# Four graph layers on one core: edges in 128 partitions, one-hots from pairs, lists loaded ahead of the keys

## Chip, cores and metric

One core of one Trainium2 chip. The time is the device time of one execution in microseconds; a kernel's time is the median of its runs. Engines are called as in the profile: PE (TensorE), DVE (VectorE), ACT (ScalarE), POOL (GpSimd), SP (SyncE).

## What is computed

Four graph layers over N = 3125 nodes with 64 features and E = 100,000 edges (src, dst), each on the normalised x and added to it:

```python
h = jnp.maximum(_layernorm(x, axis=-1), 0.0)
x = x + _L0_gnn_ref(h, edge_index_t, ...)            # attention, 4 heads, over the edges in both directions
x = x + _L1_gnn_ref(h, edge_attr_64, ..., edge_index) # two rounds: mean over dst of h[src], and of the edges' own 64 numbers
x = x + _L2_gnn_ref(h, src, dst, ...)                # mean over dst of a linear map of h[dst], h[src] - h[dst]
x = x + _L3_gnn_ref(h, edge_index, ...)              # attention, 8 heads, then a two-layer network
```

with, in the first attention,

```python
score = (att * jax.nn.leaky_relu(gl + gr, SLOPE)).sum(-1)   # gl = ngl[src], gr = ngr[dst]
alpha = ex / (denom[src] + 1e-16)
out = jax.ops.segment_sum(gr * alpha[:, :, None], src, num_segments=N)
```

Whatever an edge brings to a node, its value, its weight or a count of one, has to be brought together by node numbers that are only known at run time.

## The kernel before, in words

All engines' programs are written by hand, with semaphores. Nodes are numbered in NC = 25 chunks of 128. A matrix of 3125 x 3125 counts, cut into tiles of 128 x 128, stands for the graph in the second and third layer.

The order of the work:

- **Start.** SP loads the node numbers of all edges (`key_i`, L452 and L453), 800 edges (`EC`) in each of 125 partitions (`EP`), then x and the weights. DVE normalises x, splits each node number into chunk and remainder, ranks the edges by chunk, and so gets for every edge the row at which its record shall stand (`rowidx`, L938).
- **Scatter of the edge records.** 100 slots of eight columns each, in two buffers `recst` in turn (q = 0, 1). For a slot ACT waits until the eight scatters that last read the buffer have landed, issues the load of 125 x 8 rows of 256 B of `edge_attr_64` (L773), and copies the remainders and the row numbers (L774, L775). POOL holds until the load and the two copies are there (`hold`, L653: a wait on the semaphore, and a tiny instruction behind it), and writes eight columns by indirect DMA to `rec` (L659), one row of 72 numbers for each partition.
- **Beside it on DVE**: counts of in- and outgoing edges by one-hots (`degree_ones`, L954, compared in 16 columns, `KP`, at a time; PE adds them up in L1696 to L1698), and three sorts of the edges' keys. The third sort's result is written to memory by SP (L519), from where POOL later gathers the keys tile by tile (`TK`, L688).
- **Between scatter and attention** POOL writes each node's own rows (L677), gathers two columns of them (L681) and the keys (L688). SP loads the lists of the first three blocks (`load_block`, L533 and L534), for which it waits on the dump of the third sort, on the own rows, on all scatters and on the degree counts.
- **First attention**: 56 blocks (NB0), each 32 gathers by POOL (L698) of 128 rows of 256 B by the list `jst`, scores, running maximum and sums on DVE (L1256 to L1336), exponents on ACT. Four list and row buffers let POOL run ahead: block g's gathers wait until DVE has done block g - 3. Beside the blocks, DVE makes two other kinds of one-hots: for *matrix units* (L1284, two of 128 x 1024 a unit, 272 units; PE multiplies them to tiles of the count matrix, L1769, ACT copies them to 16 bits, L805, and stores them), from the keys `SL` and `DL`; and for the *edge records* (L1292, on PE L1777), which SP reads back from `rec`. A unit's one-hots have two buffers (`mones`) and two PSUM banks (`pw`, `pt`), and DVE waits for PE's product of the unit before last.
- **Then** three rounds of sums with the count matrix (L1810 to L1826, and others), the last attention (28 blocks of 32 gathers, again by L698), and the output, 53 rows of which are stored last (L622).

Of the kernel before, what the change touches and what calls it, by code (L numbers as in the profile page):

```python
# [22 lines left out]
P = 128  # L23
# [47 lines left out]
KP = 16  # L71
# [8 lines left out]
def build(nc, t, out):  # L80
# [3 lines left out]
    with ctx:  # L84
# [10 lines left out]
        rec = nc.dram_tensor("rec_dram", (P * NT, REC), F).ap()  # L95
        recv = rec.rearrange("(p t) f -> p t f", p=P)
# [50 lines left out]
        low_i = cols(15, I)  # L147
        iota_i = arena2[:, 2 * NG:2 * NG + P].bitcast(I)
# [110 lines left out]
        ST0 = arena2[:, 1312:1312 + 2 * (D + H0) * RB].rearrange("p (q x) -> p q x", q=2)  # L259
# [41 lines left out]

        class Heads:
# [21 lines left out]
        attr_v = t["edge_attr_64"].rearrange("(p j) d -> p j d", p=EP)  # L324
# [126 lines left out]
        def _(sp):  # L451
            sp.dma_start(key_i[0], t["dst"].rearrange("(p j) -> p j", p=EP)).then_inc(S["keys"], 16)  # L452
            sp.dma_start(key_i[1], t["src"].rearrange("(p j) -> p j", p=EP)).then_inc(S["keys"], 16)  # L453
# [64 lines left out]
            sp.wait_ge(S["sorted"], 3)  # L518
            sp.dma_start(keyd.rearrange("(p x) -> p x", p=P), SBL[l_at]).then_inc(S["lnd"], 16)  # L519
# [4 lines left out]
            for q in range(2):  # L524
                sp.wait_ge(S[f"scat{q}"], SG * 16 * GT)
# [100 lines left out]
        def _(gp):  # L626
# [28 lines left out]
            def scatter_recs(i, q, first):  # L655
                hold(S[f"attr{q}"], (i + 1) * 16, i * 4 + 2 * q + 1)
# [48 lines left out]
            gather(heads0, NB0, tab[0], lambda a: after(gp, S["av"], a.g - 3))  # L705
# [33 lines left out]
        def _(act):  # L739
# [36 lines left out]
            pairs(act, SG, stage)  # L776
# [14 lines left out]
            def weights0(a):  # L791
# [63 lines left out]
        def _(v):  # L855
# [39 lines left out]
            v.wait_ge(S["keys"], 32)  # L895
            for l in range(2):
# [4 lines left out]
                link(V.tensor_copy(bkf[l], key_i[l]))  # L901
            link(V.memset(slot[0], 0.0))
# [27 lines left out]
            for l in range(1):  # L930
# [7 lines left out]
                V.tensor_copy(rowidx[:], slot[l]).then_inc(S["rows"], 1)  # L938
# [4 lines left out]
            V.memset(vdum[:, 0:1], 0.0).then_inc(S["ev"], 1)  # L943

            def degree_ones(i, q, first):
# [188 lines left out]
            for l in range(2):  # L1134
# [3 lines left out]
                link(V.scalar_tensor_tensor(SBL[0][0:EP, 0:EC], idf[l], 4096.0, idf[1 - l], ALU.mult, ALU.add))  # L1138
                fill = SBL[0][:, EC:EC + NC * RK].rearrange("p (c m) -> p c m", m=RK)
# [70 lines left out]
            V.scalar_tensor_tensor(keys, keys, 128.0, lof[1], ALU.mult, ALU.add).then_inc(S["cb"], 1)  # L1210
# [15 lines left out]
            link(V.tensor_scalar(KI2, KI, 127, None, ALU.bitwise_and))  # L1226
            link(V.tensor_copy(SL, KI2))
# [681 lines left out]
```

## Time and profile before

| | us |
|---|---|
| median of 3 runs | 6550.56 (6545.09 to 6551.72) |
| profiled execution | 6552.76, its span 6551.0 |
| POOL busy | 4074.2 (62%) |
| DVE busy | 4597.8 (70%) |
| PE busy | 2702.2 (41%) |
| ACT busy | 1291.8 (20%) |

The busy shares are means over stages. By stage, from the timeline: start to 186, scatter 186 to 1556, own rows and keys to 1641, first attention 1641 to about 4080, sums to about 5100, last attention and output to 6551.

### The profile page before, as it was taken

The numbers are of one execution on the slowest core, as the hardware profiler recorded it, in microseconds if no ns is written. First come the engines' busy times: TensorE is split into PE (matmuls) and PEld (weight loads), VectorE is DVE, ScalarE is ACT, GpSimd is POOL, SyncE is SP. The second block draws the span as 40 slices with busy tenths as digits, with TensorE's granted clock in tenths as the row PEclk, the third lists the DMA queues.
The fourth block names the chain that finished last, engine by engine and source line by source line (L and its number), as shares of the span: only waits on it lengthen the run. The fifth ranks groups of instructions, "written<-read, shape, count | busy, mean of one in ns | idle before, by whom it ended". The sixth has DMA issues, their size and how long they took to land.

```text
span 6551.0 us, 58514 instructions
## 1 busy us (share of the span) xinstructions
PE 2702.2 (41%) x13440; PEld 1830.3 (28%) x13441; DVE 4597.8 (70%) x7056; ACT 1291.8 (20%) x4514; POOL 4074.2 (62%) x3976
## 2 busy tenths in 40 slices
PE   1667000100222222222222224367676377777755
PEld 0452000000222222222222223255454133333324
DVE  7885888886788888888888888232323367777755
ACT  0000000000111111111111110100000377777741
POOL 0777777777777777777777777300000777777740
PEclk6555555555555555555555555577776688888875
DMA  8112122211222222222222222063542233323320
GB/s 333 37 39 46 41 47 42 66 41 42 63 67 69 66 66 66 69 69 62 67 68 69 62 66 71 17 190 111 152 154 62 42 83 84 83 77 84 84 91 18
DMA packets 414116, 502.29 MB, mean 77 GB/s; under 512 B 230946, under 2 KB 266852, under 8 KB 406478
## 3 DMA queue, kind: packets, MB, share of 16 engines
q1 hardware_dynamic: 143018, 305.08, 13.9%
q0 software_dynamic: 131216, 133.88, 10.8%
q10 hardware_dynamic: 139668, 61.27, 3.4%
q14 instruction: 177, 1.45, 0.1%
q8 instruction: 37, 0.61, 0.0%
HBM read 295.34 MB, written 203.72 MB: 76 GB/s over the span
## 4 chain that ended last, share of the span: by engine, by line
POOL 58%; issue 21%; PE 9%; DVE 7%; DMA 4%; ACT 0%; POOLq 0%; DVEq 0%; SPq 0%; ACTq 0%
POOL arena L698 41%; POOL rec_dram L659 13%; PE acc L1826 3%; DMA oh<-mt_dram 2%; PE acc L1649 2%; POOL pdum L653 1%; PE acc L1651 1%; DMA V<-in_edge_attr_dram 1%; PE acc L1810 1%; POOL own_dram L677 1%; DVE arena L1448 1%; POOL arena L717 1%; DMA rec_dram<-V,rowst 1%; PE pt L1639 1%; PE acc L1777 0%
## 5 line engine op out<-in xcount | busy, mean ns | idle before, releaser
L698 POOL DMA_INDIRECT arena<-tab_dram,jst x2688 | 2789.8, 1038 | 806.8 <-issue 806.5
L659 POOL DMA_INDIRECT rec_dram<-V,rowst x800 | 1020.8, 1276 | 258.6 <-issue 254.8
L653 POOL TENSOR_TENSOR pdum<-pdum 128x1 f32<-128x1 f32 x302 | 92.7, 307 | 1202.6 <-DVE arena L1476 867.7
L1284 DVE TENSOR_TENSOR OHX<-iotab,OHX 128x1024 bf16<-128x1024 bf16 x544 | 666.0, 1224 | 74.2 <-DVE OHX L1284 33.6
L1769 PE MATMUL pw<-OHX 128*128 128x128 bf16 x1088 | 140.7, 311 | 846.2 <-DVE OHX L1284 846.2
L1769 PE MATMUL pt<-OHX 128*128 128x128 bf16 x1088 | 140.7, 311 | 832.3 <-DVE OHX L1284 832.3
L1777 PE MATMUL acc<-OHX,oh 128*128 128x64 f32 x1952 | 430.9, 422 | 21.9 <-DVE oh L1292 21.9
L839 ACT ACTIVATE arena<-arena,ew 128x64 f32<-128x64 f32 x1792 | 433.4, 334 | 32.6 <-PE acc L1850 32.6
L839 ACT ACTIVATE OHX<-arena,ew 128x64 f32<-128x64 f32 x1792 | 433.3, 334 | 2.9
L1777 PEld LDWEIGHTS acc<-OHX,oh 128*128 128x128 f32 x1952 | 420.6, 332 | 36.5 <-issue 36.5
L1722 PE MATMUL acc<-ident,oh 128*128 128x128 f32 x336 | 82.6, 427 | 820.7 <-DVE vdum L1102 820.7
L1850 PE MATMUL acc<-OHX,ident 128*128 128x512 f32 x448 | 260.7, 747 | 381.4 <-ACT OHX L839 381.4
L1090 DVE TENSOR_TENSOR oh<-oh 128x256 f32<-128x256 f32 x792 | 344.1, 435 | 39.9 <-DVE oh L1090 0.5
L1769 PEld LDWEIGHTS pw<-OHX 128*128 128x128 bf16 x1088 | 104.9, 141 | 881.2 <-DVE OHX L1284 580.3
L1769 PEld LDWEIGHTS pt<-OHX 128*128 128x128 bf16 x1088 | 105.0, 141 | 865.7 <-DVE OHX L1284 865.7
L954 DVE TENSOR_TENSOR OHX<-iota,arena 125x1024 bf16<-125x1024 f32 (+1 forms) x300 | 303.0, 1010 | 54.7 <-DVE OHX L954 16.8
L774 ACT COPY V<-arena 125x8 f32 (+1 forms) x100 | 20.5, 205 | 1463.5 <-DMA rec_dram<-V,rowst 1317.8
L1722 PEld LDWEIGHTS acc<-ident,oh 128*128 128x128 f32 x336 | 65.9, 223 | 838.5 <-DVE vdum L1102 838.5
L1448 DVE TENSOR_TENSOR arena<-arena,acc 128x192 f32 x360 | 127.6, 354 | 213.3 <-PE acc L1826 205.4
L1826 PE MATMUL acc<-V,oh 128*128 x1440 | 232.8, 318 | 106.9 <-DVE arena L1448 89.3
L1306 DVE TENSOR_TENSOR arena<-arena 128x1024 f32<-128x1024 f32 x112 | 137.3, 1226 | 190.9 <-DMA arena<-tab_dram,jst 188.9
L1850 PEld LDWEIGHTS acc<-OHX,ident 128*128 128x128 f32 x448 | 106.3, 245 | 535.0 <-issue 535.0
(492 smaller groups left out, 6480.4 us busy)
## 6 DMA issues: line engine op xcount, KB each, us to landing
oh<-mt_dram SPq DMA_DIRECT2D x90, 512.0 KB, 3.7
arena<-tab_dram,jst POOLq DMA_INDIRECT x2688, 2.5
rec_dram<-V SPq DMA_DIRECT2D x2, 17568.0 KB, 68.9
OHX<-rec_dram SPq DMA_DIRECT2D x122, 288.0 KB, 3.7
mt_dram<-oh ACTq DMA_DIRECT2D x272, 128.0 KB, 1.7
oh<-mt_dram SPq DMA_DIRECT2D x75, 416.0 KB, 3.9
rows_dram<-V SPq DMA_DIRECT2D x28, 1056.0 KB, 3.9
rows_dram<-arena SPq DMA_DIRECT2D x28, 1056.0 KB, 4.3
```

The costliest lines, as they stand in the source:

```text
L653: nc.gpsimd.tensor_tensor(pdum[:, 1:2], pdum[:, 0:1], pdum[:, 0:1], ALU.add).then_inc(S["pd"], 1)
L659: gp.indirect_dma_start(rec[:, :], bass.IndirectOffsetOnAxis(ap=rowst[:, q, k:k + 1], axis=0), recst[:, q, k, :], None).then_inc(S[f"scat{ ...
L698: gp.indirect_dma_start(hd.G[:, a.r, j, :], None, table[:, :], row_of(jst[:, a.r, j:j + 1])).then_inc(S[f"{x}g{a.r}"], 16)
L839: last = A.activation(V3r[vslot[f]][:, (k * H3 + h) * D:(k * H3 + h + 1) * D], G3[:, a.r, t, 0:D], ACT.Copy, scale=ew[:, a.q, t * H3 + h:t ...
L954: V.tensor_tensor(o[:, a:a + n], iota[0:EP, 0:wide].unsqueeze(1).to_broadcast([EP, n, wide]), values[:, k].unsqueeze(2).to_broadcast([EP, ...
L1090: V.tensor_tensor(o[r], a[r], b[r], op).then_inc(S["v"], 1)
L1284: V.tensor_tensor(o[:, c.q], iotab[:].unsqueeze(1).to_broadcast([P, GT, P]), lo[:, bass.ds(c.u * GT, GT)].unsqueeze(2).to_broadcast([P, GT ...
L1448: V.tensor_tensor(o, o, group_sum(g), ALU.add).then_inc(S["cadd"], 1)
L1769: last = nc.tensor.matmul((pw, pt)[c.q][:, k // 2 * P:(k // 2 + 1) * P], mones[0][:, c.q, k, :], mones[1][:, c.q, k, :], start=k % 2 == 0, ...
L1777: last = nc.tensor.matmul(o, roh[:, c.q, k, :], RG[:, c.r, k, 0:D], start=False, stop=True, skip_group_check=True)
L1826: last = nc.tensor.matmul(group_sum(g), mring[:, slot, g * 4 + k, :], hsp[:, bass.ds(rows[g * 4 + k] * (3 * D), 3 * D)], start=k == 0, sto ...
L1850: last = nc.tensor.matmul(row_bank(2 * f + k // RK), ident[:], V3r[vslot[f]][:, k * 512:(k + 1) * 512], start=k % RK == 0, stop=k % RK == ...
```

## The change

- **Edges in 128 partitions.** `EP` is 128 and `EC` 784. Partition 0 holds 432 edges (`EF`), the other 127 hold 784 each; the places of partition 0 beyond the 432 get chunk 31 and row numbers behind the record table. Every load from the edges' arrays is now two: partitions 1 to 127, and partition 0. There are 98 slots instead of 100.
- **One-hots from pairs.** The compared values stand doubled, as two equal 16-bit numbers side by side (`lo2`, `bk2`, and `SL`, `DL` at twice their width), and the comparison's innermost run is such a pair against two neighbours of `iotab`, also 16 bits. `KP` is 14, and the chunk one-hots are 26 wide (`NCW`).
- **Four buffers and banks for matrix units.** `mones` has four slots, `unit_bank` gives each its own PSUM bank; DVE and PE wait for the unit four back. The record buffers `RG` move to `arena2`, `ST0` to `V3`.
- **Lists early, keys late.** SP loads the first three blocks' lists without waiting for the third sort and the scatters. POOL's key gathers go behind the gathers of block 2.

```diff
-EP = 125
-EC = E // EP
+EP = P
+EC = 784
+EF = E - (EP - 1) * EC
...
-KP = 16
+KP = 14
+NCW = NC + NC % 2
...
+        def unit_bank(slot):
+
+            return (accw, pu, pt[:, 0:512], pt[:, 512:1024])[slot]
...
-        attr_v = t["edge_attr_64"].rearrange("(p j) d -> p j d", p=EP)
+        attr_0 = t["edge_attr_64"][0:EF, :].rearrange("(p j) d -> p j d", p=1)
+        attr_v = t["edge_attr_64"][EF:E, :].rearrange("(p j) d -> p j d", p=EP - 1)
...
-            sp.dma_start(key_i[0], t["dst"].rearrange("(p j) -> p j", p=EP)).then_inc(S["keys"], 16)
-            sp.dma_start(key_i[1], t["src"].rearrange("(p j) -> p j", p=EP)).then_inc(S["keys"], 16)
+            for l, name in enumerate(("dst", "src")):
+                sp.dma_start(key_i[l][1:EP, :], t[name][EF:E].rearrange("(p j) -> p j", p=EP - 1)).then_inc(S["keys"], 16)
+                sp.dma_start(key_i[l][0:1, 0:EF], t[name][0:EF].rearrange("(p j) -> p j", p=1)).then_inc(S["keys"], 16)
...
-            sp.wait_ge(S["sorted"], 3)
-            sp.dma_start(keyd.rearrange("(p x) -> p x", p=P), SBL[l_at]).then_inc(S["lnd"], 16)
...
-            for q in range(2):
-                sp.wait_ge(S[f"scat{q}"], SG * 16 * GT)
...
             for b in range(3):
                 load_block(heads0, Group(0, b), own0v)
+            sp.wait_ge(S["sorted"], 3)
+            sp.dma_start(keyd.rearrange("(p x) -> p x", p=P), SBL[l_at]).then_inc(S["lnd"], 16)
+            for q in range(2):
+                sp.wait_ge(S[f"scat{q}"], SG * 16 * GT)
...
+            def taken0(a):
+
+                if isinstance(a.g, int) and a.g == 3:
...
+                    gather_keys()
...
-                nc.scalar.dma_start(recst[:, q, :, 0:D], attr_v[:, c, :]).then_inc(S[f"attr{q}"], 16)
+                nc.scalar.dma_start(recst[1:EP, q, :, 0:D], attr_v[:, c, :]).then_inc(S[f"attr{q}"], 16)
+                nc.scalar.dma_start(recst[0:1, q, :, 0:D], attr_0[:, bass.ds((j * 2 + q) * GT, GT), :]).then_inc(S[f"attr{q}"], 16)
...
-                    V.tensor_tensor(o[:, a:a + n], iota[0:EP, 0:wide].unsqueeze(1).to_broadcast([EP, n, wide]),
-                                    values[:, k].unsqueeze(2).to_broadcast([EP, n, wide]), ALU.is_equal).then_inc(S["dg"], 1)
+                    V.tensor_tensor(paired(o[:, a:a + n]), iota_pairs(n, wide, EP),
+                                    values[:, k, :].unsqueeze(2).to_broadcast([EP, n, wide // 2, 2]), ALU.is_equal).then_inc(S["dg"], 1)
...
-                after(v, S["mmm"], c.u - 1)
...
+                after(v, S["mmm"], c.u - 3)
+                for k, lo in enumerate((SL, DL)):
+                    V.tensor_tensor(paired(mones[c.slot][:, k]), iota_pairs(GT, P),
+                                    lo[:, bass.ds(c.u * (2 * GT), 2 * GT)].rearrange("p (t e) -> p t e", e=2).unsqueeze(2).to_broadcast([P, GT, P // 2, 2]),
+                                    ALU.is_equal).then_inc(S["moh"], 1)
```

In the first issues of SP before, the two key loads have 125 partitions, and x stands right behind them (`arena` is where the keys lie, the numbers behind a name are the shape):

```order
L452 DMA arena<-in_dst_dram 125x800
L453 DMA arena<-in_src_dram 125x800
L455 DMA X<-in_x_dram 128x24x64
L456 DMA X<-in_x_dram 53x64
L459 DMA OHX<-in_L_gnn_Wl_dram 64x64
```

Now each is one of 127 partitions and one of a single partition:

```order
L462 DMA arena<-in_dst_dram 127x784
L463 DMA arena<-in_dst_dram 1x432
L462 DMA arena<-in_src_dram 127x784
L463 DMA arena<-in_src_dram 1x432
L465 DMA X<-in_x_dram 128x24x64
L466 DMA X<-in_x_dram 53x64
L469 DMA OHX<-in_L_gnn_Wl_dram 64x64
```

The loads of x are two places further down the same queue.

ACT's first slots before, each a load (`V` holds `recst`) and two copies, the second of the row numbers (`rowst`):

```order
L748 COPY oh<-pt 64x128
L773 DMA V<-in_edge_attr_dram 125x8x64
L774 COPY V<-arena 125x8
L775 COPY rowst<-arena 125x8
L773 DMA V<-in_edge_attr_dram 125x8x64
L774 COPY V<-arena 125x8
L775 COPY rowst<-arena 125x8
```

and now:

```order
L768 COPY oh<-pt 64x128
L792 DMA V<-in_edge_attr_dram 127x8x64
L793 DMA V<-in_edge_attr_dram 1x8x64
L794 COPY V<-arena 128x8
L795 COPY rowst<-arena 128x8
L792 DMA V<-in_edge_attr_dram 127x8x64
L793 DMA V<-in_edge_attr_dram 1x8x64
L794 COPY V<-arena 128x8
L795 COPY rowst<-arena 128x8
```

A slot has two loads, and the copies cover 128 partitions.

On POOL between the scatters and the attention, own rows (L677), two small gathers (L681), holds (L653), key gathers (`OHX<-keys_dram`) and the first block's gathers (`arena<-tab_dram`, 32 each) stood so:

```order
L677 DMA own_dram<-arena,rst_u 57344x64 x50
L653 TENSOR_TENSOR pdum<-pdum 128x1 x2
L681 DMA ps<-tabl_dram,nfi 128x64 x2
L653 TENSOR_TENSOR pdum<-pdum 128x1 x3
L688 DMA OHX<-keys_dram,arena 128x256 x8
L688 DMA OHX<-keys_dram,arena 64x256
L653 TENSOR_TENSOR pdum<-pdum 128x1
L698 DMA arena<-tab_dram,jst 128x64 x32
```

and now:

```order
L687 DMA own_dram<-arena,rst_u 57344x64 x50
L663 TENSOR_TENSOR pdum<-pdum 128x1 x2
L691 DMA ps<-tabl_dram,nfi 128x64 x2
L663 TENSOR_TENSOR pdum<-pdum 128x1
L710 DMA arena<-tab_dram,jst 128x64 x32
L663 TENSOR_TENSOR pdum<-pdum 128x1
L710 DMA arena<-tab_dram,jst 128x64 x32
L663 TENSOR_TENSOR pdum<-pdum 128x1
L710 DMA arena<-tab_dram,jst 128x64 x32
L663 TENSOR_TENSOR pdum<-pdum 128x1 x3
L700 DMA OHX<-keys_dram,arena 128x256 x8
L700 DMA OHX<-keys_dram,arena 64x256
```

The nine key gathers and their three holds stand behind three blocks of gathers.

## Rows read from the trace of the kernel before

**Rows 1.** Page, chain that ended last: shares by engine, by line.

```profile
POOL 58%; issue 21%; PE 9%; DVE 7%; DMA 4%; ACT 0%; POOLq 0%; DVEq 0%; SPq 0%; ACTq 0%
POOL arena L698 41%; POOL rec_dram L659 13%; PE acc L1826 3%; DMA oh<-mt_dram 2%; PE acc L1649 2%; POOL pdum L653 1%; PE acc L1651 1%; DMA V<-in_edge_attr_dram 1%; PE acc L1810 1%; POOL own_dram L677 1%; DVE arena L1448 1%; POOL arena L717 1%; DMA rec_dram<-V,rowst 1%; PE pt L1639 1%; PE acc L1777 0%
```

**Rows 2.** Lines by form: xcount | busy us, mean ns | idle before, releaser.

```profile
L698 POOL DMA_INDIRECT arena<-tab_dram,jst x2688 | 2789.8, 1038 | 806.8 <-issue 806.5
L659 POOL DMA_INDIRECT rec_dram<-V,rowst x800 | 1020.8, 1276 | 258.6 <-issue 254.8 <-DMA V<-in_edge_attr_dram 3.7 <-POOL pdum L653 0.2
L1284 DVE TENSOR_TENSOR OHX<-iotab,OHX 128x1024 bf16<-128x1024 bf16 x544 | 666.0, 1224 | 74.2 <-DVE OHX L1284 33.6 <-PE pw L1769 4.5
...
L653 POOL TENSOR_TENSOR pdum<-pdum 128x1 f32<-128x1 f32 x302 | 92.7, 307 | 1202.6 <-DVE arena L1476 867.7 <-DMA V<-in_edge_attr_dram 180.5 <-DMA rows_dram<-arena 50.3
...
L677 POOL DMA_INDIRECT own_dram<-arena,rst_u x50 | 53.5, 1069 | 15.1 <-issue 15.1
```

**Rows 3.** POOL's timeline behind the scatters: start, length (us), instruction [idle before].

```profile
1554.45 1.19 POOL L659 DMA_INDIRECT rec_dram<-V,rowst  x1 [0.30 <-issue]
...
1628.42 0.75 POOL L653 TENSOR_TENSOR pdum<-pdum 128x1 f32<-128x1 f32 x3
...
1640.76 0.97 POOL L698 DMA_INDIRECT arena<-tab_dram,jst  x1 [0.15 <-issue]
```

**Rows 4.** VectorE's timeline, start and the end of its sorts to block 0.

```profile
14.00 1.82 DVE L875 TENSOR_REDUCE st<-X 128x25 f32<-128x1600 f32 x1 [6.78 <-DMA X<-in_x_dram]
...
180.76 0.58 DVE L938 CAST arena<-arena 125x800 uint32<-125x800 f32 x1
...
1574.46 0.75 DVE L1098 TENSOR_SCALAR oh<-oh,sgn 128x1024 f32<-128x1024 f32 x1
...
1605.78 0.06 DVE L1215 MEMSET vdum<- 1x1 f32 x1
1642.08 2.48 DVE L1219 TENSOR_TENSOR OHX<-OHX,arena 128x1024 f32<-128x1024 f32 x2 [36.24 <-DMA OHX<-keys_dram,arena]
...
1660.03 2.53 DVE L1256 SCALAR_TENSOR_TENSOR arena<-arena,jst 128x64 f32<-128x64 f32 x8
1685.06 2.48 DVE L1306 TENSOR_TENSOR arena<-arena 128x1024 f32<-128x1024 f32 x2 [22.50 <-DMA arena<-tab_dram,jst]
...
1716.95 2.48 DVE L1322 TENSOR_TENSOR V<-arena,V 128x1024 f32<-128x1024 f32 x2
```

**Rows 5.** The chain in order of time: start us, us, what.

```profile
4.21 9.70 DMA X<-in_x_dram
...
246.67 3.48 DMA rec_dram<-V,rowst
250.33 4.64 DMA V<-in_edge_attr_dram
```

**Rows 6.** Four stretches: key loads; scatters without edge load; the last two stores.

```profile
core 0: us, PE busy (x) PEld busy (x) DVE busy (x) ACT busy (x) POOL busy (x), PEclk, DMA share, GB/s
3.20:5.20 2.00, 0.00 (x0) 0.00 (x0) 1.13 (x1) 0.00 (x0) 1.94 (x7) 1.00 0.32 126
255.00:256.40 1.40, 0.78 (x9) 0.62 (x9) 0.86 (x2) 0.00 (x0) 1.10 (x2) 0.50 0.12 27
6546.00:6549.00 3.00, 0.00 (x0) 0.00 (x0) 0.00 (x0) 0.00 (x0) 0.00 (x0) 0.50 0.86 218
6549.50:6550.20 0.70, 0.00 (x0) 0.00 (x0) 0.00 (x0) 0.00 (x0) 0.00 (x0) 0.50 0.08 17
```

**Rows 7.** The SP queue's timeline: the first list load.

```profile
1632.61 0.34 SPq L533 DMA_DIRECT2D jst<-meta_dram  x1
```

**Rows 8.** Timeline of a late block: a one-hot and the gather beside it.

```profile
4007.44 4.99 DVE L1284 TENSOR_TENSOR OHX<-iotab,OHX 128x1024 bf16<-128x1024 bf16 x4
4007.57 1.91 POOL L698 DMA_INDIRECT arena<-tab_dram,jst  x1 [0.30 <-issue]
```

**Rows 9.** ACT's timeline: the second edge load.

```profile
182.03 2.15 ACTq L773 DMA_DIRECT2D V<-in_edge_attr_dram  x1
```

More of the change, by code:

```diff
@@ L33 @@
 assert NG % 4 == 2 and NG <= P
+assert 0 < EF <= EC and EC % (2 * GT) == 0 and EF % (2 * GT) == 0 and EC % 28 == 0
 NG0 = 2 * NG
@@ L704, in _ @@
             gp.wait_ge(S["cb"], 1)
-            gather(heads0, NB0, tab[0], lambda a: after(gp, S["av"], a.g - 3))
+            def taken0(a):
+                if isinstance(a.g, int) and a.g == 3:
+                    held[0] += 3
+                    gather_keys()
+                    held[0] -= 3
+                after(gp, S["av"], a.g - 3)
+            gather(heads0, NB0, tab[0], taken0)
             for q in range(2):
@@ L767, in _, with stage @@
             act.wait_ge(S["rows"], 1)
-            def stage(i, q, first):
+            def stage(i, q, j):
                 c = bass.ds((i * 2 + q) * GT, GT)
-                if not first:
-                    act.wait_ge(S[f"scat{q}"], i * 16 * GT)
-                nc.scalar.dma_start(recst[:, q, :, 0:D], attr_v[:, c, :]).then_inc(S[f"attr{q}"], 16)
+                after(act, S[f"scat{q}"], i * 16 * GT)
+                nc.scalar.dma_start(recst[1:EP, q, :, 0:D], attr_v[:, c, :]).then_inc(S[f"attr{q}"], 16)
+                nc.scalar.dma_start(recst[0:1, q, :, 0:D], attr_0[:, bass.ds((j * 2 + q) * GT, GT), :]).then_inc(S[f"attr{q}"], 16)
                 nc.scalar.copy(recst[:, q, :, D:D + 1], lof[0][:, c].unsqueeze(2)).then_inc(S["recst"], 1)
                 nc.scalar.copy(rowst[:, q, :], rowidx[:, c]).then_inc(S["recst"], 1)
-            pairs(act, SG, stage)
+            full = EF // (2 * GT)
+            for q in range(2):
+                stage(0, q, 0)
+            with act.Fori(1, full) as i:
+                for q in range(2):
+                    stage(i, q, i)
+            with act.Fori(full, SG) as i:
+                for q in range(2):
+                    stage(i, q, i - full)
             for q in range(2):
@@ L894, in _ @@
             V.memset(vdum[:, 0:1], 0.0).then_inc(S["ev"], 1)
-            v.wait_ge(S["keys"], 32)
+            for l in range(2):
+                link(V.memset(cols(l)[0:1, EF:EC], 0.0))
+            v.wait_ge(S["keys"], 64)
             for l in range(2):
@@ L901, in _ @@
                 link(V.tensor_copy(bkf[l], key_i[l]))
+                link(V.memset(bkf[l][0:1, EF:EC], 31.0))
             link(V.memset(slot[0], 0.0))
@@ L937, in _ @@
                 link(V.scalar_tensor_tensor(slot[l], pos[0], float(NT), pos[1], ALU.mult, ALU.add))
-                V.tensor_copy(rowidx[:], slot[l]).then_inc(S["rows"], 1)
+                link(V.tensor_copy(rowidx[:], slot[l]))
+                v.wait_ge(S["pix"], 2)
+                V.tensor_scalar(rowidx[0:1, EF:EC], ramp_i[0:1, 0:EC - EF], float(P * NT), None, ALU.add).then_inc(S["rows"], 1)
             v.wait_ge(S["lin"], 1)
@@ L943, in _, with paired, iota_pairs @@
             V.memset(vdum[:, 0:1], 0.0).then_inc(S["ev"], 1)
+            def paired(o):
+                return o.rearrange("p t (n e) -> p t n e", e=2)
+            def iota_pairs(tiles, wide, parts=P):
+                return iotab[0:parts, 0:wide].rearrange("p (n e) -> p n e", e=2).unsqueeze(1).to_broadcast([parts, tiles, wide // 2, 2])
+            for l in range(2):
+                for o, values in ((lo2[l], lof[l]), (bk2[l], bkf[l])):
+                    link(V.tensor_copy(o, values.unsqueeze(2).to_broadcast([EP, EC, 2])))
             def degree_ones(i, q, first):
@@ L1209, in _ @@
             link(V.scalar_tensor_tensor(keys, keys, 128.0, lof[0], ALU.mult, ALU.add))
-            V.scalar_tensor_tensor(keys, keys, 128.0, lof[1], ALU.mult, ALU.add).then_inc(S["cb"], 1)
+            link(V.scalar_tensor_tensor(keys, keys, 128.0, lof[1], ALU.mult, ALU.add))
+            V.memset(SBL[0][0:1, EF:EC], float(NC << 19)).then_inc(S["cb"], 1)
             v.wait_ge(S["cb"], 1)
```

70 lines of the change are left out of this document (35 added, 35 removed).

## The prediction

> **What bounds the kernel now.** I read the chain of work that ended last first. GpSimd (POOL) holds 58% of it and "issue" another 21%, and by line two kinds of indirect DMA lead: the gathers of the two attentions (L698) with 41% and the scatter of edge records (L659) with 13% [rows 1]. The groups by line say why: each indirect DMA costs POOL its own time plus about 0.30 us of issue, 1038 + 300 ns for a gather, 1276 + 318 ns for a scatter [rows 2]. The POOL timeline then shows no hole: the last scatter ends at 1555.6, the first gather starts at 1640.8, and between them POOL works through own-row scatters (50 in 53.5 + 15.1 = 68.6 us [rows 2]), two small gathers and nine key gathers [rows 3]. Of the two operands that a scatter needs, the edge rows arrive by a load that ACT issues (L773). POOL's holds waited for such loads 180.5 us in all [rows 2], which the first one alone explains: it can go out only when the row indices stand, at 181.3 [rows 4]. So in the scatter stage POOL is the bound, 1369 us for 100 slots of eight scatters, 13.7 us a slot, and the loads hide: a load lands 4.64 us after its issue, the scatters before it 3.48 us after theirs [rows 5], together some 8 us beside the 13 us that POOL spends on the other slot.
>
> **The load of the edge rows is the step that I weigh most.** It goes from 125 partitions to 127 (and one partition by itself). How many DMA engines a transfer gets is seen in the stretches [rows 6]. The kernel's last DMA writes 53 rows of 256 B (L622): its stretch shows a DMA share of 0.08 and 17 GB/s, while the 128-partition write ahead of it shows 0.86 and 218 GB/s. 53 is prime, and 0.08 is little more than one engine of sixteen. The key loads of 125 partitions show 0.32, which is five of sixteen, and 126 GB/s, so 25.2 GB/s an engine with rows of 3200 B. 125 divides by five, 53 by nothing up to sixteen, 128 by sixteen. 127 is prime as well, so I take one engine for it. The Trainium skill has this as a rule (DMA: Bandwidth & Descriptors, section "Why a DMA increments its semaphore by 16 and not by 1"): the engine count is the largest number up to 16 that divides the slowest dimension of both sides, and it names 127 partitions as a case of one engine. By that rule the change pays the price below; a trace of 53 and 125 partitions agrees with it, and no row here shows 127.
>
> **Part by part.**
>
> *Keys.* Two loads of 127 x 784 x 4 B are 796.5 KB. On one engine at 25.2 GB/s that is 31.6 us, on five it was 6.3 [rows 6]. The load of x stands behind them in the same queue. It ended at 13.9 [rows 5], and VectorE (DVE) started on it at 14.0 [rows 4]; it would end about 25 us later. From there to the row indices at 181.3 [rows 4] DVE is a chain. Its 784 columns for 800 save 2%, some 2 us, and the four new fills cost about 1. Net **+24 us** to the first edge load. Bounds: 0 if 127 partitions spread, 31.6 if nothing else overlaps.
>
> *Edge loads.* A load has 127 x 8 rows of 256 B, 260 KB. At 17 GB/s that is 15.3 us. The scatters need the same engine: with no load in flight the DMA share is 0.12 in that stage [rows 6], and eight scatters will now be spread over a longer slot, so I put 10% on top: 17.0 us a load. Both slots' loads use the one engine, so a pair of slots cannot take less than 34.0 us, where POOL took 27.4. The other limit, one slot's own cycle, is: 1.6 us fixed (4.64 us less 256 KB at five times 17 GB/s [rows 5, 6]), 17.0 load, 1.0 for the two holds (13.7 less eight times 1.59), eight scatters, some 2 us to land. A scatter of 128 rows at 1.15 + 0.30 us (the own-row scatters, which have 128 rows, average 68.6 / 50 = 1.37 [rows 2]) makes 11.3, so 32.9 in all. The engine wins narrowly: 49 pairs x 34.0 = 1666 us. Bounds: with 15.3 us a load and no sharing the slot's cycle decides, 31.2; with 25% on top instead of 10% the pair is 38.3. The first load is issued at 181.4 + 24 = 205.4, lands its last at 205.4 + 1.6 + 1666 = 1873, and the last eight scatters end at 1884 against 1555.6. That scatters get cheaper by their 128 rows (1.37 to 1.45 against 1.59) and fewer (784 for 800), some 120 us on POOL, is swallowed: POOL then waits for loads, in nearly every slot.
>
> *One-hots of node degrees, in pairs.* They shorten DVE's way to the third sort, which ended at 1605.8 [rows 4]. With the scatter ending at 1884 DVE is hundreds of us early whether they get faster or not, so this is worth nothing in the sum.
>
> *Lists ahead of the keys.* After the last scatter POOL takes the 50 own-row scatters, now with no sort beside them, at 0.97 + 0.30 us like the first gather [rows 3]: 63.5 for 68.6. The nine key gathers with their holds (1628.4 to 1640.4, 12 us [rows 3]) move behind three blocks of gathers. Their cover goes, though: the first list was issued by SP at 1632.6 [rows 7] and needs at least 3.5 us, like the shorter transfer of [rows 5], so the first gather would start near 1636 in the old count, 4.5 us earlier and not 12. From last scatter to first gather 85 becomes 76 us, and the first gather starts at 1960, **+319 us**. The keys then cost their 12 us, between blocks 2 and 3: **+12**. Behind them DVE waits: it cannot begin block 0 until the keys are unpacked (18 us from 1642.1 to 1660 before, and some 3 more for widened tables), and POOL's block 4 waits for DVE's product of block 0. That product ended 34 us after DVE began on the gathered rows (1685.1 to 1719.4 [rows 4]); with shorter one-hots about 27. So 2 + 21 + 2.5 + 27 = 52 us against 41 for block 3's gathers: **+11** once, bounds 0 and 25. After it DVE is ahead again, since its block is about 40 us of work before and less after, POOL's 43.
>
> *One-hots of matrix units, in pairs, with four buffers and banks.* 544 of them took 1224 ns each [rows 2]. An unpaired one is the upper bound; the nearest row of the same 128 x 1024 that runs faster is L1098, at 0.75 [rows 4]. I take 0.75, since the pair gives a 16-bit stream with step one: 4.6 us a block less on DVE. POOL bounds these blocks, so DVE gets longer waits for gathers and nothing else. One thing does reach POOL: where the first one-hot of a block starts, the gather beside it takes 1.91 us [rows 8] for 0.97 [rows 3]. Ending at 0.75 it should take about 0.45 less, over 56 blocks **-25 us**; bounds 0 and, if all of the 0.94 goes, -53. After the last gather three units of one-hots lie on DVE's path: **-4**.
>
> *The sum.* 319 + 12 + 11 - 25 - 4 = 313. The profiled execution took 6552.8 us (span 6551.0), 2 us above the median of 6550.6, so the same sum serves for both: 6866, said as **6865 us**.
>
> **The rivals.**
>
> 1. *The 127-partition load spreads over the engines after all.* For it: the row for 53 partitions is a store, of rows that lie elsewhere, and the keys are the only wide odd-sized loads. Against: both shapes follow divisors. Then POOL stays the bound, at its new price: 98 slots x (1.0 + 8 x 1.45) = 1235 us from 186, the scatter ends at 1421, 135 earlier, the first gather 144 earlier, and 12 + 11 - 25 - 4 leaves -150: **6400 us**, faster. It decides from about 9 us a load, where two holds, eight scatters and landing cover it.
> 2. *The slots go one after the other.* If ACT, which issues both loads and the small copies in order, is held in its issue while the engine's queue is full, the slots no longer overlap: 49 x 2 x (1.6 + 15.3 + 1.0 + 11.3 + 2) = 3058 from 205.4, the scatter ends at 3263 for 1884, and 6865 becomes **8245**. Against: before, the second load, issued while the first was in flight, held ACT for 2.15 us and no more [rows 9].
> 3. *The paired one-hots hold POOL off.* If every gather beside a one-hot took the 1.91 us that now one in a block takes [rows 8], five gathers a block would lose 0.94 each over 56 blocks, 263 us: with the -25 gone **7155 us**. Against: the mean of all gathers is 1038 ns [rows 2], in a block of 32 some 2.2 us above 0.97 each, which two such gathers fill. [...]
>
> **How the numbers follow.** Forecast 0.82, rival 1 0.07, rival 2 0.03, rival 3 0.06, and 0.02 for a time within 0.2%, about what a measurement can tell from no change. The forecast's own spread comes from the pair: 31.2 to 38.3 us is -137 to +211, and the unknown terms (0 to 25, 0 to -53, the start) add some 40 on both sides. That gives 6690 to 7115; to leave out no more than 2 in 10 with the rivals I take 6660 to 7180, which takes in rival 3. Slower 0.91, same 0.02, faster 0.07.
>
> **What would show it.** A landing of 17 to 20 us for the edge loads, a DMA share near 0.06 above the scatters', POOL waiting for them in most slots, POOL's busy share near 0.6 in the scatter stage and its end near 1884. DVE's start on x near 39. One-hots of 128 x 1024 near 0.75 us, and no gain from them. A first gather near 1960. Wrong would be: edge loads that still land in 5 us (rival 1), POOL idle for over 15 us in every slot (rival 2), gathers of the first attention above 1.1 us on average (rival 3).

## The result and the profile after

The changed kernel takes 6944.84 us (median of 8 runs, 6936.76 to 6952.55) against 6551.14 (8 runs): ratio 1.06, 95% interval 1.0589 to 1.0612. It is slower, by 394 us. Its profiled execution has a span of 6944.5 us, before 6551.0. Set side by side by the starts and ends on POOL's timeline, the 393.5 us come from these places:

| stretch | before | after | difference | forecast |
|---|---|---|---|---|
| start to first edge load | 181.4 | 211.7 | +30.3 | +24 |
| first edge load to end of last scatter | 1374.3 | 1663.9 | +289.6 | +304 |
| to first gather | 85.1 | 74.8 | -10.4 | -9 |
| first gather to block 3's | 129.4 | 161.7 | +32.3 | +23 |
| blocks 3 to 55 | 2311.2 | 2367.9 | +56.7 | -25 |
| all behind | 2469.6 | 2464.6 | -5.0 | -4 |

The +23 is the keys' 12 us and the 11 us that the prediction put at block 4, one block later.

The chain of waits of the changed kernel, by engine and by line (as rows 1):

```profile
POOL 48%; DMA 18%; issue 18%; PE 9%; DVE 5%; ACTq 1%; ACT 0%; SPq 0%; DVEq 0%; POOLq 0%
POOL arena L710 41%; DMA V<-in_edge_attr_dram 12%; POOL rec_dram L669 5%; DMA rec_dram<-V,rowst 4%; PE acc L1874 3%; DMA oh<-mt_dram 2%; PE acc L1697 2%; PE acc L1858 1%; PE acc L1699 1%; POOL pdum L663 1%; POOL own_dram L687 1%; POOL arena L737 1%; DVE arena L1496 1%; ACTq L793 1%; PE pt L1687 0%
```

DMA, 4% before, has 18%: the edge loads (`V<-in_edge_attr_dram`) alone went from 1 to 12%, the landings of the scatters from 1 to 4%. In the chain's pieces in order of time, one pair of slots reads:

```profile
701.41 16.63 DMA V<-in_edge_attr_dram
...
729.58 5.23 DMA rec_dram<-V,rowst
734.84 0.07 ACTq L792
...
735.39 16.57 DMA V<-in_edge_attr_dram
```

The load takes 16.6 us, the holds and the first seven scatters 11.5 (718.0 to 729.6), the eighth from its start to its landing 5.2, and 0.6 go to the next load's issue: 34.0 us a pair here, (1875.5 - 231.9) / 49 = 33.5 on the mean. The load of before took 4.64, the landing 3.48 [rows 5]. That one engine does the load is seen where nothing else runs, in two stretches of the key loads, which have 127 partitions too (as rows 6):

```profile
core 0: us, PE busy (x) PEld busy (x) DVE busy (x) ACT busy (x) POOL busy (x), PEclk, DMA share, GB/s
...
3.20:5.20 2.00, 0.00 (x0) 0.00 (x0) 1.13 (x1) 0.00 (x0) 1.94 (x7) 1.00 0.07 27
10.00:20.00 10.00, 0.00 (x0) 0.00 (x0) 0.00 (x0) 0.00 (x0) 0.00 (x0) 1.00 0.06 26
```

A share of 0.06 to 0.07 is one engine of sixteen, with 26 to 27 GB/s, where 125 partitions had 0.32 and 126 GB/s [rows 6]. ACT shows what that does to the issue of the *next* DMA:

```profile
246.18 0.24 ACTq L792 DMA_DIRECT2D V<-in_edge_attr_dram  x1
246.60 14.40 ACTq L793 DMA_DIRECT2D V<-in_edge_attr_dram  x1
...
262.65 0.23 ACTq L792 DMA_DIRECT2D V<-in_edge_attr_dram  x1
263.05 14.14 ACTq L793 DMA_DIRECT2D V<-in_edge_attr_dram  x1
```

L792, the 127 partitions, is issued in 0.23 us. L793, one partition on the same queue, holds ACT for 14 us, until the first is nearly through. In the SP queue the same holds up x:

```profile
1.75 5.88 SPq L462 DMA_DIRECT2D arena<-in_src_dram  x1
7.67 15.03 SPq L463 DMA_DIRECT2D arena<-in_src_dram  x1
22.75 0.42 SPq L465 DMA_DIRECT2D X<-in_x_dram  x1
```

```profile
38.55 1.82 DVE L903 TENSOR_REDUCE st<-X 128x25 f32<-128x1600 f32 x1 [31.35 <-DMA X<-in_x_dram]
```

DVE starts on x at 38.6 instead of 14.0 [rows 4]. POOL's waits, and the groups by line and form (as rows 2):

```profile
POOL pdum L663 <- DMA V<-in_edge_attr_dram: 701.5, 98, 225.2
...
POOL pdum L663 <- DMA jst<-meta_dram: 35.8, 3, 28.6
```

```profile
L710 POOL DMA_INDIRECT arena<-tab_dram,jst x2688 | 2835.6, 1055 | 807.1 <-issue 805.8
L669 POOL DMA_INDIRECT rec_dram<-V,rowst x784 | 834.6, 1065 | 254.7 <-issue 252.6
...
L1331 DVE TENSOR_TENSOR OHX<-iotab,OHX 128x1024 bf16<-128x1024 bf16 x408 | 283.5, 695 | 57.4 <-DVE OHX L1331 18.9 <-DVE oh L1331 8.3 <-PE pw L1817 3.2
```

98 waits for edge loads, one for each slot: the first 225.2 us, the other 97 some 4.9 us each. Scatters are cheaper (1065 ns against 1276) and the paired one-hots faster (695 ns against 1224) [rows 2]. Neither shortens the kernel, and the gathers are longer, 1055 ns against 1038.

### The profile page after: what moved, and what is told of

Same layout as the page of the kernel before. It is cut to its first block, busy times and chain, and to the rows that moved or that the text cites. A ratio compares the mean times of both kernels' runs of the same rounds, so it can differ in the third digit from the quotient of the medians.

```text
span 6944.5 us, 58810 instructions
## 1 busy us (share of the span) xinstructions
PE 2694.8 (39%) x13392; PEld 1828.5 (26%) x13393; DVE 4180.9 (60%) x7108; ACT 1291.5 (19%) x4510; POOL 3921.6 (56%) x3956
## 4 chain that ended last, share of the span: by engine, by line
POOL 48%; DMA 18%; issue 18%; PE 9%; DVE 5%; ACTq 1%; ACT 0%; SPq 0%; DVEq 0%; POOLq 0%
POOL arena L710 41%; DMA V<-in_edge_attr_dram 12%; POOL rec_dram L669 5%; DMA rec_dram<-V,rowst 4%; PE acc L1874 3%; DMA oh<-mt_dram 2%; PE acc L1697 2%; PE acc L1858 1%; PE acc L1699 1%; POOL pdum L663 1%; POOL own_dram L687 1%; POOL arena L737 1%; DVE arena L1496 1%; ACTq L793 1%; PE pt L1687 0%
## 5 line engine op out<-in xcount | busy, mean ns | idle before, releaser
L710 POOL DMA_INDIRECT arena<-tab_dram,jst x2688 | 2835.6, 1055 | 807.1 <-issue 805.8
L669 POOL DMA_INDIRECT rec_dram<-V,rowst x784 | 834.6, 1065 | 254.7 <-issue 252.6
L867 ACT ACTIVATE arena<-arena,ew 128x64 f32<-128x64 f32 x1792 | 433.4, 333 | 32.9 <-PE acc L1898 32.9
L1825 PE MATMUL acc<-arena,oh 128*128 128x64 f32 x1952 | 427.6, 420 | 22.3 <-DVE oh L1340 22.3
L1825 PEld LDWEIGHTS acc<-arena,oh 128*128 128x128 f32 x1952 | 417.4, 329 | 36.8 <-issue 36.7
L1354 DVE TENSOR_TENSOR arena<-arena 128x1024 f32<-128x1024 f32 x112 | 137.8, 1230 | 433.0 <-DMA arena<-tab_dram,jst 430.7
L794 ACT COPY V<-arena 128x8 f32 (+1 forms) x98 | 20.1, 205 | 1770.4 <-issue 1770.4
L1266 DVE TENSOR_TENSOR OHX<-OHX,arena 128x1024 f32<-128x1024 f32 x2 | 2.4, 1224 | 565.5 <-DMA OHX<-keys_dram,arena 565.5
L1331 DVE TENSOR_TENSOR OHX<-iotab,OHX 128x1024 bf16<-128x1024 bf16 x408 | 283.5, 695 | 57.4 <-DVE OHX L1331 18.9
L822 ACT ACTIVATE arena<-dc 128x476 f32<-128x476 f32 x56 | 59.3, 1059 | 1200.5 <-DVE dc L1321 1200.5
L1817 PE MATMUL pt<-OHX 128*128 128x128 bf16 x544 | 70.3, 310 | 425.3 <-DVE OHX L1331 425.3
```

The source lines that it names most:

```text
L710: gp.indirect_dma_start(hd.G[:, a.r, j, :], None, table[:, :], row_of(jst[:, a.r, j:j + 1])).then_inc(S[f"{x}g{a.r}"], 16)
L867: last = A.activation(V3r[vslot[f]][:, (k * H3 + h) * D:(k * H3 + h + 1) * D], G3[:, a.r, t, 0:D], ACT.Copy, scale=ew[:, a.q, t * H3 + h:t ...
L1331: V.tensor_tensor(paired(mones[c.slot][:, k]), iota_pairs(GT, P), lo[:, bass.ds(c.u * (2 * GT), 2 * GT)].rearrange("p (t e) -> p t e", e=2 ...
L1817: last = nc.tensor.matmul(unit_bank(c.slot)[:, k // 2 * P:(k // 2 + 1) * P], mones[c.slot][:, 0, k, :], mones[c.slot][:, 1, k, :], start=k ...
L1825: last = nc.tensor.matmul(o, roh[:, c.q, k, :], RG[:, c.r, k, 0:D], start=False, stop=True, skip_group_check=True)
```

## Experiments

A time without an interval is that of a single run. The changed kernel's own eight runs differ by 16 us, so a difference of 6 or 9 us between times shows nothing by itself; there the traces have to carry the reading. Other lines of an edit, such as counts of semaphores, are left out (`...`).

**1. The edge load in 126 and 1 partitions.**

```diff
...
-nc.scalar.dma_start(recst[1:EP, q, :, 0:D], attr_v[:, c, :]).then_inc(S[f"attr{q}"], 16)
+nc.scalar.dma_start(recst[1:127, q, :, 0:D], attr_v[0:126, c, :]).then_inc(S[f"attr{q}"], 16)
+nc.scalar.dma_start(recst[127:EP, q, :, 0:D], attr_v[126:EP - 1, c, :]).then_inc(S[f"attr{q}"], 16)
```

> The changed kernel with its edge load of 127 partitions split into 126 and 1 (partition 0's own load stays, the key loads stay 127). Theory (127 partitions get one DMA engine, and that engine sets the slot): 126 = 14 x 9, so the load gets fourteen engines and lands in under 5 us. POOL is the bound again: 98 slots x (1.0 + 8 x 1.39 us, the scatters' mean in the changed kernel) = 1187 us from about 216, so the last scatter ends near 1403 instead of 1875.5, all behind it comes 473 us earlier: 6470, 6420 to 6530. Rival (the second load of a slot, the one-partition one, or the number of rows is what holds ACT and the slots): one more small load makes nothing better, 6930 to 6990.

6500.4 us, with the last scatter at 1406.4. One partition fewer in the load takes 444 us off, and the kernel is faster than before (6562.7 in the same series). ACT's issues and POOL's waits:

```profile
706.22 0.34 ACTq L792 DMA_DIRECT2D V<-in_edge_attr_dram  x1
706.73 0.66 ACTq L793 DMA_DIRECT2D V<-in_edge_attr_dram  x1
707.55 0.64 ACTq L794 DMA_DIRECT2D V<-in_edge_attr_dram  x1
```

```profile
POOL pdum L663 <- DMA V<-in_edge_attr_dram: 210.1, 1, 210.1
```

The load's followers are issued in 0.66 us instead of 14, and POOL waits for one load, the first. A slot takes 12.1 us, (1406.4 - 217.7) / 98, as worked out. The rival falls: a third small load in the slot costs nothing that shows.

**2. The same in 122 and 5 partitions.**

```diff
-recst[1:127, q, :, 0:D], attr_v[0:126, c, :]
+recst[1:123, q, :, 0:D], attr_v[0:122, c, :]
...
```

> The same with 122 and 5 partitions. 122 = 2 x 61. Theory (engines by divisor): two engines, 488 rows each at 16.3 ns (1024 rows took 16.7 us on one engine) is 8.0 us, with 1.6 fixed a landing of 9.5 to 10. A slot's own cycle is 9.7 + 1 + 11.1 + 2 = 23.8 us, a pair on POOL 24.2: just at the point from which the load would decide, so within 0 to 130 us of the split 126 + 1, 6470 to 6600. Rival (no such divisor rule, the load spreads once it is not 127, or it never does): a landing like that of the split 126 + 1, or still 16 us and 6930 to 6990.

6513.4 us, 13 above the split 126 + 1. The next issue now holds ACT for 6.6 us, between 0.66 and 14:

```profile
705.64 0.25 ACTq L792 DMA_DIRECT2D V<-in_edge_attr_dram  x1
706.05 6.61 ACTq L793 DMA_DIRECT2D V<-in_edge_attr_dram  x1
```

```profile
POOL pdum L663 <- DMA V<-in_edge_attr_dram: 231.1, 9, 217.9
```

POOL waits for loads nine times, eight of them 13 us together. The packets of a load span 8.1 us here (median of the slots), 15.6 with 127 partitions and 1.9 with 126. Two engines are just enough, so the load's price steps with the divisor: 127, 122 and 126 partitions hold the next issue for 14.1, 6.6 and 0.66 us.

**3. Without partition 0's own load.**

```diff
...
-nc.scalar.dma_start(recst[0:1, q, :, 0:D], attr_0[:, bass.ds((j * 2 + q) * GT, GT), :]).then_inc(S[f"attr{q}"], 16)
```

> The changed kernel without partition 0's own edge load (432 edges' values stay zero, so the output differs); the 127-partition load stays. Theory (the one engine is busy all the time): eight rows of 1024 fewer, 0.13 us a slot, 6930. Rival (the engine has room, but ACT is held some 14 us in issuing the second load and so sends the next slot's load too late): without the second load the next slot's is queued earlier, a slot takes about 15.5 us instead of 16.75, 6820.

6939.2 us, 6 less, which lies within the changed kernel's own runs; in the trace a slot takes 16.64 us for 16.77, the 0.13 us of the theory. So ACT's 14 us in the issue are not what sets the slot: without them ACT waits as long for the landing of the scatters. Rival 2 of the prediction needed ACT's hold to keep the slots apart. The hold is there, and the slots overlap all the same.

**4. The kernel before with its 125 partitions in 113 and 12.**

```diff
...
-nc.scalar.dma_start(recst[:, q, :, 0:D], attr_v[:, c, :]).then_inc(S[f"attr{q}"], 16)
+nc.scalar.dma_start(recst[0:113, q, :, 0:D], attr_v[0:113, c, :]).then_inc(S[f"attr{q}"], 16)
+nc.scalar.dma_start(recst[113:EP, q, :, 0:D], attr_v[113:EP, c, :]).then_inc(S[f"attr{q}"], 16)
```

> The kernel before with one edit: its edge load of 125 partitions split into 113 and 12. 113 is prime. Theory (engines by divisor, 16.3 ns a row of 256 B on one engine, as in the changed kernel): 904 rows and eight of the twelve partitions' 96 on that engine are 14.9 us a slot against POOL's 13.7, ACT held some 12.5 us in the second issue, 100 slots end near 1685 instead of 1555.6; behind them some 5 us less for the own-row scatters without a sort beside them: 6675, 6640 to 6720. Rival (what costs in the changed kernel is the new layout, 128 partitions with spare rows and 784 columns, not the count of engines): 6545 to 6565.

6811.3 us: with 113 partitions in the load the old kernel is 258 us slower, twice what was expected. The rival falls. The size was missed because only the engine's limit was counted. The chain shows the slot's own cycle:

```profile
698.68 15.25 DMA V<-in_edge_attr_dram
713.98 0.10 issue
...
725.94 3.82 DMA rec_dram<-V,rowst
...
729.93 0.24 ACTq L773
730.33 15.50 DMA V<-in_edge_attr_dram
```

15.3 for the load, 12.0 for holds and seven scatters at 1.19 + 0.30, 3.8 for the eighth with its landing, 0.6 for the issue: 31.65 a pair (32.5 on the mean), where the engine alone would need 29.8.

**5. The key gathers behind block 1.**

```diff
-if isinstance(a.g, int) and a.g == 3:
-    held[0] += 3
+if isinstance(a.g, int) and a.g == 2:
+    held[0] += 2
     gather_keys()
-    held[0] -= 3
+    held[0] -= 2
```

> The changed kernel with the key gathers on POOL behind block 1 instead of block 2. Theory (POOL's wait of 28.6 us for block 3's list behind the key gathers exists because SP loads that list only after DVE has begun block 0, which needs the keys): block 2's 40 us of gathers now cover the keys' unpacking, the wait goes, the gap between two blocks shrinks from 41 to 13 us, 6917. Rival (the wait only moves to block 3 or 4, since DVE is the late one): no change, 6935 to 6955.

6935.9 us, 9 less and not 28. The time alone can't be told from the rival's "no change"; the traces tell the two apart. In the changed kernel POOL's timeline had, with the SP queue's and DVE's behind it,

```profile
2070.22 0.75 POOL L663 TENSOR_TENSOR pdum<-pdum 128x1 f32<-128x1 f32 x3
...
2081.25 0.91 POOL L700 DMA_INDIRECT OHX<-keys_dram,arena  x1 [0.30 <-issue]
2110.75 1.10 POOL L663 TENSOR_TENSOR pdum<-pdum 128x1 f32<-128x1 f32 x1 [28.59 <-DMA jst<-meta_dram]
2111.99 1.92 POOL L710 DMA_INDIRECT arena<-tab_dram,jst  x1
```

```profile
2104.31 2.06 SPq L552 DMA_DIRECT2D arena<-rec_dram  x4
2106.78 0.33 SPq L539 DMA_DIRECT2D jst<-meta_dram  x1
```

```profile
2083.72 2.48 DVE L1266 TENSOR_TENSOR OHX<-OHX,arena 128x1024 f32<-128x1024 f32 x2 [565.47 <-DMA OHX<-keys_dram,arena]
...
2104.22 2.53 DVE L1303 SCALAR_TENSOR_TENSOR arena<-arena,jst 128x64 f32<-128x64 f32 x8
```

nine key gathers, then 28.6 us of waiting: block 3's list goes out at 2106.8, since SP sends it only when DVE has started on block 0 (2104.2), and DVE unpacks the keys from 2083.7. With the keys one block earlier:

```profile
2040.36 0.21 POOL L663 TENSOR_TENSOR pdum<-pdum 128x1 f32<-128x1 f32 x1
2040.72 0.98 POOL L710 DMA_INDIRECT arena<-tab_dram,jst  x1 [0.15 <-issue]
...
2085.13 0.21 POOL L663 TENSOR_TENSOR pdum<-pdum 128x1 f32<-128x1 f32 x1
```

The wait is gone, as expected, and not moved. But block 2's gathers, 40.1 us when DVE stood still, take 44.8 beside DVE's work, and from the first gather to block 5's the gain is 26 us. The rest was given back by a period of 44.9 us instead of 44.7 in blocks 4 to 55 and by some 4 us between the last gather and the next attention's first. The two periods differ no more than those of runs with the same attention (44.7 to 44.85 in experiments 1 to 3), so this part isn't explained.

**6. Unpaired one-hots of matrix units.**

```diff
-V.tensor_tensor(paired(mones[c.slot][:, k]), iota_pairs(GT, P),
-    lo[...].rearrange("p (t e) -> p t e", e=2).unsqueeze(2).to_broadcast([P, GT, P // 2, 2]), ...)
+V.tensor_tensor(mones[c.slot][:, k], iotab[:].unsqueeze(1).to_broadcast([P, GT, P]),
+    lo[...].rearrange("p (t e) -> p t e", e=2)[:, :, 0:1].to_broadcast([P, GT, P]), ...)
```

> The changed kernel with the one-hots of matrix units compared unpaired again (each value once, 128 neighbours of the 16-bit iota), four buffers and banks kept. Theory (the paired one-hots, at 0.69 us each, are what made POOL's block longer, 44.7 us against 43.6, since each gather beside them takes 1.4 us for 0.95): the one-hots take 1.22 us again, the period of blocks 4 to 55 falls to 43.6, 51 x 1.07 = 55 us, 6890. Rival (the longer period comes from something else that moved, the record buffers or the four banks): one-hots at 1.22 us and still 44.5 to 44.8 a block, 6935 to 6955.

6910.9 us, 34 less where 55 were expected, with one-hots at 1225 ns and a period (the time from one block's first gather to the next block's) of 44.0 us. The slower one-hot gives the faster kernel. The period stays 0.4 us above that of before; the four buffers and banks and the moved record buffers, which stayed, were not run by themselves. In the changed kernel the two engines stood so:

```profile
4044.85 1.53 DVE L1331 TENSOR_TENSOR OHX<-iotab,OHX 128x1024 bf16<-128x1024 bf16 x2 [0.18 <-DVE OHX L1331]
4044.95 1.41 POOL L710 DMA_INDIRECT arena<-tab_dram,jst  x1 [0.30 <-issue]
...
4046.55 1.52 DVE L1331 TENSOR_TENSOR oh<-iotab,OHX 128x1024 bf16<-128x1024 bf16 x2 [0.17 <-DVE OHX L1331]
4046.66 1.39 POOL L710 DMA_INDIRECT arena<-tab_dram,jst  x1 [0.30 <-issue]
```

A gather of 0.95 us takes 1.4: it ends at 4046.36, as the second one-hot beside it does (4046.38). I added up, over blocks 4 to 55, what each gather takes above 0.95 us, by the DVE instruction that had started last when the gather ended. Beside the one-hots of matrix units it is 99.4 us paired and 104.2 unpaired, so the pairs cost no more there. The difference is in what follows them: 43.2 against 13.4 us beside the record one-hots (L1340), 33.7 against 19.2 beside a block's first product (L1354). All in all it is 232 us in the changed kernel, 195 unpaired, 177 before. Taken per block off the periods of 44.69, 44.03 and 43.62, this leaves 40.2 to 40.3 us each time, close to the 40.1 of a block beside which DVE stood still. So the lengthened gathers are the whole of the longer period.

**7. All together, with pairs, unpaired, and with both one-hots of a unit in one instruction.** The edge load of experiment 1, the keys of experiment 5, the key loads split too, and for the third version the merged one-hot:

```diff
-sp.dma_start(key_i[l][1:EP, :], t[name][EF:E]...).then_inc(S["keys"], 16)
+sp.dma_start(key_i[l][1:127, :], t[name][EF:E - EC]...).then_inc(S["keys"], 16)
+sp.dma_start(key_i[l][127:EP, :], t[name][E - EC:E]...).then_inc(S["keys"], 16)
...
-for k, lo in enumerate((SL, DL)):
-    V.tensor_tensor(paired(mones[c.slot][:, k]), iota_pairs(GT, P), ...)
+V.tensor_tensor(paired(mones[c.slot].rearrange("p o t n -> p (o t) n")), iota_pairs(2 * GT, P), ...)
```

> Edge loads of 126 and 1 partitions, key loads split the same way, key gathers behind block 1, one-hots paired. Theory: the keys' split gives back the later start, first edge load at 184 instead of 212 us, 28 us; the earlier keys 10 us, as they did in the changed kernel: 6500 - 38 = 6462, 6445 to 6480. Rival (the third sort on DVE, which ended at 1516 us with the 126 split, now ends behind the point where POOL wants the keys): POOL waits before the key gathers, 6480 to 6510.

> The same with unpaired one-hots of matrix units. Theory: 55 us less than with pairs, 6407, 6390 to 6425. Rival (the pairs are not what lengthens the blocks): 6445 to 6480.

> The same with pairs, both one-hots of a unit in one instruction of 128 x 2048 (about 1.4 us) instead of two of 0.7. Theory (a gather beside a one-hot ends only where one of DVE's instructions ends, so fewer and longer instructions in step with the gather's own 1.25 us cost less): gathers beside them 1.1 us instead of 1.4, a block of 43.6 to 44.1 us, 6405 to 6430. Rival (what a gather loses goes by DVE's time in this mode, however it is cut): no change against the paired version, 6445 to 6480.

| version | us | ratio to before | period |
|---|---|---|---|
| paired | 6439.1 | 0.983 (0.9812 to 0.9848) | 44.53 |
| unpaired | 6406.0 | 0.9775 (0.9757 to 0.9792) | 43.97 |
| merged pairs | 6388.1 | 0.9751 (0.9733 to 0.9768) | 43.69 |

The paired one came out 6 us below its range, the merged one 17 below. The unpaired one lies in its range, but by some luck: it gained 33 us over the paired one, not 55. The merged runs (6387.6 to 6393.4) lie all below the unpaired (6400.4 to 6408.9). The keys' split is worth what was expected, the first edge load goes out at 183.4 instead of 211.7. The merged instruction takes 1.22 us for two one-hots, as long as one unpaired:

```profile
L1334 DVE TENSOR_TENSOR OHX<-iotab,OHX 128x2048 bf16<-128x2048 bf16 x204 | 249.6, 1224 | 33.1 <-DVE OHX L1334 19.0 <-DVE oh L1334 8.2 <-PE pw L1820 4.4
```

The gathers' excess falls to 181 us, from 225 in the paired version. DVE saves as much as with pairs, and POOL's block is nearly as short as before (43.69 us for 43.62). The rival falls, but the theory's mechanism is not borne out with it. In the paired version most gathers beside these one-hots take 1.35 to 1.45 us, and 213 of the 390 that are over 1.1 us end within 30 ns of the end of a DVE instruction. In the merged version 119 of the 206 gathers beside them take 1.05 to 1.1 us and 53 some 1.9, the mean is 1.31 us for 1.32, and of its 207 gathers over 1.1 us not one ends with a DVE instruction. So merging pays by fewer lengthened gathers, 207 for 390; what makes a gather wait, no run here shows.

**8. The merged version with the keys ahead of block 0 again.**

```diff
-if isinstance(a.g, int) and a.g == 2:
+if isinstance(a.g, int) and a.g == 0:
...
```

> The fastest version so far (edge and key loads split 126 + 1, both one-hots of a unit in one instruction, key gathers behind block 1) with the key gathers put back ahead of block 0. The scatter ends at 1378 there, the own rows at 1451, the third sort on DVE only at 1488. Theory (the late keys let POOL gather while the sort still runs): POOL waits for the sort's dump to about 1492 and gathers the keys to 1504, first gather at 1506 instead of 1461, 45 later, of which the 12 behind block 1 come back: 33 to 40 us slower, 6420 to 6430. Rival (the keys' place is worth nothing, as POOL's time for them is the same): 6380 to 6395.

6414.5 us (ratio 0.9792, 0.9776 to 0.9808), 26 slower for 33 to 40 expected:

```profile
1490.76 0.19 POOL L665 TENSOR_TENSOR pdum<-pdum 128x1 f32<-128x1 f32 x1 [34.06 <-DMA keys_dram<-oh]
1491.41 0.96 POOL L702 DMA_INDIRECT OHX<-keys_dram,arena  x1 [0.45 <-issue]
...
1502.69 0.98 POOL L712 DMA_INDIRECT arena<-tab_dram,jst  x1 [0.15 <-issue]
```

POOL waits 34 us for the third sort's dump, and its first gather comes 41 us later than in the merged version. The late keys pay where POOL is done before the sort. In the changed kernel the sort had ended 357 us ahead of the last scatter. There they cost by the table above, 10.4 us won up to the first gather and 32.3 lost behind it; early keys were not run in it.

## Why the prediction held, and where it did not

Measured are 6945 us for 6865, inside the range of 6660 to 7180. The mechanism that the prediction weighed most is the one that the runs show; other steps failed, and are named below.

- *The load of 127 partitions on one engine* decided the result, and the runs show it as a cause: experiment 1 takes it away, experiment 2 halves it, experiment 4 puts it into the old kernel. Of the two limits worked out, the prediction let the engine win with 34.0 us a pair over the slot's own cycle with 32.9. Measured are 33.5 on the mean, and the step "the engine wins narrowly" does not hold: the two limits work together. In the median the last packet of a slot's scatters ends 0.07 us before the last packet of the other slot's load, as if they stood behind it on the one engine. Only when they have landed does ACT issue the next load, and until that begins nothing moves, as two such gaps and the load between them show (as rows 6):

```profile
core 0: us, PE busy (x) PEld busy (x) DVE busy (x) ACT busy (x) POOL busy (x), PEclk, DMA share, GB/s
700.50:701.90 1.40, 1.35 (x7) 0.95 (x5) 0.70 (x2) 0.00 (x0) 0.38 (x2) 0.50 0.00 0
705.00:717.00 12.00, 1.97 (x8) 1.57 (x8) 10.12 (x17) 0.30 (x2) 7.36 (x7) 0.50 0.14 40
717.50:718.90 1.40, 0.00 (x0) 0.00 (x0) 1.33 (x3) 0.00 (x0) 0.64 (x1) 0.50 0.00 0
```

Between the 98 loads stand 68 gaps of 1 us or more; all gaps together are 128 us, 1.3 a slot. A load's packets span 15.6 us with the scatters beside them, where the sum had 17.0, so the 10% for sharing was too much; the gaps were not in the engine's 34.0 us at all. The two errors nearly cancel: that the pair came within 0.5 us of the forecast is in part luck.
- *Keys*: +30.3 for +24, inside the bounds. x came as forecast. The rest is a DVE loop of 25 rounds whose turn idles 0.61 us instead of 0.40, in all 5.4 us, for a reason that the trace doesn't show.
- *One-hots of node degrees*: worth nothing, as said. The third sort ended at 1518 instead of 1606, and DVE then waited 565 us for the keys.
- *Lists ahead of the keys*: 10.4 us to the first gather for 9. The step that failed here is "+11 once, bounds 0 and 25". It looked for the wait at block 4, for DVE's product. The wait came at block 3, 28.6 us long, for a list that SP holds back until DVE has started. Keys, wait and holds are 41.4 us; the three blocks ahead of them, with DVE standing still, gave 9.1 back (40.1 us each, 129.4 together before), so the stretch cost 32 us for 23.
- *One-hots of matrix units*: 0.695 us, as taken (0.75). The step that failed is the "-25 us; bounds 0 and, if all of the 0.94 goes, -53" for what reaches POOL. It took it that only the first gather beside the one-hots pays, and less for a shorter one-hot. In its place the period grew by 1.07 us, over 51 periods 55 us. Unpaired one-hots give 34 of them back (experiment 6). That much is rival 3's, at an eighth of its 263 us: gathers beside a paired one-hot took 1.4 us, not 1.91, and the loss against unpaired ones lies beside the instructions behind. Where the other 21 come from stays open.

The missed terms, 6 + 9 + 82, less the 14 by which the scatter stage came shorter and some 2 elsewhere, are the 80 us between 6865 and 6945.

The key loads of 127 partitions show a DMA share of 0.06 to 0.07, and the issue behind a load of edges is held for 14.1 us with 127 partitions, 12.6 to 12.9 with 113, 6.6 with 122 and 0.66 with 126. The Trainium skill's rule that the prediction cites (DMA: Bandwidth & Descriptors, section "Why a DMA increments its semaphore by 16 and not by 1") is borne out by that, as far as shares and holds show the number of engines.

A gather of 0.95 us took 1.4 beside one-hots that DVE compares from two tiles in SBUF. The Trainium skill (SBUF — State Buffer, section "Who interferes with whom") has it that a DVE instruction with two SBUF inputs contends with a GpSimd instruction that reads SBUF. The trace agrees that gathers lose time there; whether a port is the reason, no run here shows.

## What to carry to other kernels

Before giving a transfer more partitions, look at the number that is left once a special partition is split off: 127 instead of 126 cost 444 us here, and a DMA of a single partition behind it on the queue held its issuing engine for 14 us. A faster instruction on an engine that is not the bound can lengthen the one that is; count what it does to its neighbours' instructions, and try fewer, longer ones. When loads are moved ahead in a queue, follow the next load of the same kind too, and what it waits for.

## What had not been expected of the hardware

- Scatters of 128 rows took 0.96 us at the least, those of 125 rows 1.18 (1.19 in [rows 3]). With the load out of the way (experiment 1) a slot costs POOL 12.1 us instead of 13.7, and the stage from first to last scatter is 1189 us long instead of 1368.
- The issue of a DMA returns at once (0.23 us for 1016 rows); the next one on the same queue pays, 14.1, 6.6 or 0.66 us.
- A one-hot from pairs of 128 x 2048 took 1.22 us, two of 128 x 1024 took 0.69 each.
